# Fusion attention: one maximum over all 1500 keys, key rows loaded instead of transposed

## What was changed

All scores of a pair (four banks) are made before one maximum and one exponential over 1500 keys; the weighted sums of the pair stay in one accumulation, and one division ends them. Key rows are loaded, in another layout of the context, and no longer made by transposes. There are three places for the keys of a pair in place of two; the third takes the room of the next block's weights, whose load moves behind the stage. GpSimd has no part in the stage any more. The old functions (running maximum, rescaling, transposes of key rows, staging of queries) are left out of this cut of the diff.

```diff
@@ -277,11 +276,16 @@
         sq0 = [t.rearrange("p r c -> p (r c)")[:, 0:T].rearrange("p (k t) -> p k t", k=KD) for t in O]
         std_v, std_l = (t.rearrange("p r c -> p (r c)")[:, 0:T] for t in O)
 
-        m_q = [t[:, 0:P].rearrange("p (j q) -> p j q", j=2) for t in pe_q]
-        m_at = [R[:, o:o + NK + CHUNKS * KT * C] for o in (2 * MT * T, 0, NK + CHUNKS * KT * C)]
-        m_ctxT = [[ctxT_all[:, :], m_at[0][:, 0:NK]], [t[:, 0:NK] for t in m_at[1:]]]
-        m_ctxN = [[t.rearrange("p (t c) -> p t c", c=C) for t in ts] for ts in
-                  ([ctxN_all[:, :], m_at[0][:, NK:]], [t[:, NK:] for t in m_at[1:]])]
+        m_at = [(ctxT_all[:, :], ctxN_all[:, :])] + [
+            (t[:, o:o + NK], t[:, o + NK:o + NK + NT * C]) for t, o in
+            ((R, 2 * MT * T), (WA, 0), (WA, NK + NT * C), (R, 0), (R, NK + NT * C))]
+        m_ctxT = [[m_at[2 * n + j][0] for j in range(2)] for n in range(3)]
+        m_ctxN = [[m_at[2 * n + j][1].rearrange("p (t c) -> p t c", c=C) for j in range(2)] for n in range(3)]
+        m_flat = XA[:, :, :].rearrange("p k t -> p (k t)")
+        m_p = [WB[:, o:o + NK] for o in (2 * NT * P, 2 * NT * P + NK)]
+        m_pT = [WB[:, o:o + NT * P].rearrange("p (t q) -> p t q", t=NT) for o in (0, NT * P)]
+        m_o = [WB[:, o:o + C] for o in (2 * NT * P + 2 * NK, 2 * NT * P + 2 * NK + C)]
+        m_scores = psum[:, 0:CHUNKS, 0:CK]
 
         z_p = [t[:, 0:HEADS * S] for t in pe_q] + [t.rearrange("p r c -> p (r c)")[:, 0:HEADS * S] for t in O]
         z_v = [t.rearrange("p (t c) -> p t c", t=NT) for t in
...
@@ -544,7 +496,7 @@
             def chunk(b, c, slot, name):
                 load(ctxT[slot][:, :], a["ctxT"][:, bass.ds(b * NK + c * CK, CK)], name)
                 load(ctxN[slot][0:TK, :, :].rearrange("p t c -> p (t c)"),
-                     a["ctx"][bass.ds((b * CHUNKS + c) * TK, TK), :], name)
+                     a["ctx"][bass.ds(b * TK, TK), bass.ds(c * (KT * C), KT * C)], name)
...
@@ -595,24 +547,35 @@
                 load(x_wv, a["x_wv"][bass.ds(l, 1)].rearrange("o p m -> p (o m)"), "xatt_in")
                 load(x_wo, a["x_wo"][bass.ds(l, 1)].rearrange("o (k p) m -> p (o k) m", p=P), "xatt_in")
 
+            def m_columns(i):
+                for j in range(2):
+                    b = 2 * i + j
+                    load(m_ctxT[i % 3][j], a["ctxT"][:, b * NK:(b + 1) * NK], f"m_columns{i % 3}")
+
+            def m_rows(i):
+                for j in range(2):
+                    b = 2 * i + j
+                    load(m_ctxN[i % 3][j][0:TK].rearrange("k t x -> k (t x)"), a["ctx"][b * TK:(b + 1) * TK, :],
+                         f"m_rows{i % 3}")
+
+            sp.wait_ge(sem("z_pv"), NT * B)
+            for i in range(2):
+                m_columns(i)
+                m_rows(i)
+            emptied(sp, ("down", 1, 1))
+            m_columns(2)
+            m_rows(2)
+            sp.wait_ge(sem("m_scores"), 1)
+            m_columns(3)
+            for i in range(3, HB):
+
+                if i + 1 < HB:
+                    sp.wait_ge(sem("m_scores"), i - 1)
+                    m_columns(i + 1)
+                sp.wait_ge(sem("m_pv"), i - 2)
+                m_rows(i)
+            sp.wait_ge(sem("m_pv"), HB)
             attention_weights(0)
-
-            def two_contexts(b, p):
-
-                for j in range(2):
-                    load(m_ctxT[p][j], a["ctxT"][:, bass.ds((2 * b + j) * NK, NK)], f"m_ctx{p}")
-
-
-            sp.wait_ge(sem("z_pv"), NT * B)
...
@@ -1138,7 +973,39 @@
                     nc.scalar.activation(g, g, ACT.Silu).then_inc(sem("silu"), 1)
             for h in range(2):
                 copy(("q1", h), XA[:, 0, half(h)], scale=float(D) ** -0.5)
-            attention("x1", 0, None)
+            def m_exps(i):
+                act.wait_ge(sem("m_max"), i + 1)
+                if i > 1:
+                    act.wait_ge(sem("m_turned"), PARTS3 * (i - 1))
+                nc.scalar.activation(m_p[i % 2].rearrange("p (c k) -> p c k", c=CHUNKS), m_scores, ACT.Exp,
+                                     bias=nmax_all[:, i % 2:i % 2 + 1], accum_out=lsum_all[:, i % 2:i % 2 + 1])\
+                    .then_inc(sem("m_exp"), 1)
+
+            def m_turned(i, g):
+
+                act.wait_ge(sem("m_turned"), PARTS3 * i + g + 1)
+                if i > 1 and g == 0:
+                    act.wait_ge(sem("m_pv"), i - 1)
+                nc.scalar.activation(m_pT[i % 2][0:TK, 4 * g:4 * g + 4, :],
+                                     bank[4 + (PARTS3 * i + g) % 2][0:TK, :].rearrange("p (t q) -> p t q", t=4),
+                                     ACT.Copy).then_inc(sem("m_pT"), 1)
+
+            def m_back(i):
+                act.wait_ge(sem("m_back"), i + 1)
+                nc.scalar.activation(XB[:, 0, i * PR:(i + 1) * PR].rearrange("p (j s) -> p j s", j=2),
+                                     bank[6 + i % 2][:, C:2 * C].rearrange("p (j q) -> p j q", j=2)[:, :, 0:S],
+                                     ACT.Copy).then_inc(sem("m_kept"), 1)
+
+            m_exps(0)
+            for i in range(HB):
+                m_turned(i, 0)
+                m_turned(i, 1)
+                if i + 1 < HB:
+                    m_exps(i + 1)
+                m_turned(i, 2)
+                if i > 0:
+                    m_back(i - 1)
+            m_back(HB - 1)
...
@@ -1598,7 +1398,33 @@
                 for m in range(KD):
                     add_to_x(("down", h, m), m, h)
 
-            attention("x1", 0, None)
+            def m_maximum(i):
+
+                dve.wait_ge(sem("m_scores"), i + 1)
+                if i > 1:
+                    dve.wait_ge(sem("m_exp"), i - 1)
+                V.tensor_reduce(nmax_all[:, i % 2:i % 2 + 1], m_scores, AX_XY, ALU.max, negate=True)\
+                    .then_inc(sem("m_max"), 1)
+
+            def m_divide(i):
+
+                dve.wait_ge(sem("m_exp"), i + 1)
+                if i > 1:
+                    dve.wait_ge(sem("m_normed"), i - 1)
+                then(V.reciprocal(rl[i % 2][:, 0:1], lsum_all[:, i % 2:i % 2 + 1]))
+                dve.wait_ge(sem("m_pv"), i + 1)
+                if i > 1:
+                    dve.wait_ge(sem("m_back"), i - 1)
+                V.tensor_scalar(m_o[i % 2], bank[6 + i % 2][:, 0:C], rl[i % 2][:, 0:1], None, ALU.mult)\
+                    .then_inc(sem("m_normed"), 1)
+
+            m_maximum(0)
+            for i in range(HB):
+                if i > 0:
+                    m_divide(i - 1)
+                if i + 1 < HB:
+                    m_maximum(i + 1)
+            m_divide(HB - 1)
             for h in range(2):
                 for m in range(KD):
                     emptied(dve, ("mgate", h, m))
...
@@ -2287,7 +1977,62 @@
                 emptied(pe, ("down", h, 1))
                 product(("q1", h), [(m_w[:, k], X[:, k, half(h)]) for k in range(KD)])
             emptied(pe, ("q1", 1))
-            attention("x1", 0, None, None, None)
+
+            def m_scored(i):
+                pe.wait_ge(sem(f"m_columns{i % 3}"), 32 * (i // 3 + 1))
+                if i > 0:
+                    pe.wait_ge(sem("m_exp"), i)
+                for u in range(CHUNKS):
+                    for j in range(2):
+                        at = i * PR + j * S
+                        mm = pe.matmul(bank[u][QP * j:QP * (j + 1), 0:CK], m_flat[:, at:at + QP],
+                                       m_ctxT[i % 3][j][:, u * CK:(u + 1) * CK], start=True, stop=True)
+                mm.then_inc(sem("m_scores"), 1)
+
+            def m_turned(i, g):
+                if g == 0:
+                    pe.wait_ge(sem("m_exp"), i + 1)
+                n = PARTS3 * i + g
+                if n > 1:
+                    pe.wait_ge(sem("m_pT"), n - 1)
+                for k in range(4):
+                    t = 4 * g + k
+                    mm = pe.transpose(bank[4 + n % 2][0:TK, k * P:(k + 1) * P], m_p[i % 2][:, t * TK:(t + 1) * TK], ident)
+                mm.then_inc(sem("m_turned"), 1)
+
+            def m_attended(i, g):
+                if g == 0:
+                    pe.wait_ge(sem(f"m_rows{i % 3}"), 32 * (i // 3 + 1))
+                    if i > 1:
+                        pe.wait_ge(sem("m_kept"), i - 1)
+                pe.wait_ge(sem("m_pT"), PARTS3 * i + g + 1)
+                for t in range(4 * g, 4 * g + 4):
+                    for j in range(2):
+                        q = slice(QP * j, QP * (j + 1))
+                        mm = pe.matmul(bank[6 + i % 2][q, 0:C], m_pT[i % 2][0:TK, t, q], m_ctxN[i % 3][j][0:TK, t, :],
+                                       start=(t == 0), stop=(t == NT - 1))
+                if g == PARTS3 - 1:
+                    mm.then_inc(sem("m_pv"), 1)
+
+            def m_back(i):
+                pe.wait_ge(sem("m_normed"), i + 1)
+                mm = pe.transpose(bank[6 + i % 2][:, C:2 * C], m_o[i % 2], ident)
+                mm.then_inc(sem("m_back"), 1)
+
+            m_scored(0)
+            for i in range(HB):
+                if i + 1 < HB:
```

(231 more changed lines are left out.)

## The computation

```python
memory_proj = jnp.einsum('bme,de->bmd', memory, W_mem)
scores = jnp.einsum('bnd,bmd->bnm', hidden_states, memory_proj) / jnp.sqrt(jnp.float32(D))
attn = jax.nn.softmax(scores, axis=-1)
memory_context = jnp.einsum('bnm,bmd->bnd', attn, memory_proj)
gate_input = jnp.concatenate([hidden_states, memory_context], axis=-1)
gate = jax.nn.sigmoid(jnp.einsum('bnf,df->bnd', gate_input, W_gate) + b_gate)
fused = hidden_states + gate * memory_context
return _rmsnorm(fused, norm_w)
```

## The kernel as it stood

| | before |
|---|---|
| time, median of 3 runs | 1589.75 us (1589.52 to 1590.13) |
| the profiled execution: time, span | 1590.39 us, 1588.6 us |
| TensorE (PE) busy | 1473.9 us, 93% |
| VectorE (DVE) busy | 946.9 us, 60% |
| ScalarE (ACT) busy | 621.6 us, 39% |
| GpSimd (POOL) busy | 539.5 us, 34% |
| loaded and moved by DMA | 82.96 MB, mean 52 GB/s |
| chain that ended last, by engine | PE 79%, DVE 13%, POOL 3%, issue 2%, ACT 2% |

### One profiled run, no edit

One profiled execution on the slowest core, in us unless ns is written; L12 is line 12 of the kernel. 1 busy time (PEld: TensorE's weight loads), 2 busy tenths in 40 slices (PEclk: granted clock), 3 DMA queues, 4 the chain that ended last, 5 costly groups with the idle time before them and its releaser, 6 DMA issues.

```text
span 1588.6 us, 21924 instructions
## 1 busy us (share of the span) xinstructions
PE 1473.9 (93%) x8042; PEld 780.1 (49%) x8043; DVE 946.9 (60%) x1605; ACT 621.6 (39%) x1014; POOL 539.5 (34%) x425
## 2 busy tenths in 40 slices
PE   7889999999999799989988899999999889999998
PEld 3346555555555454456654354554344345554344
DVE  6887666666666163123437577777343767777440
ACT  1253566666666521035542333334122333333131
POOL 1710688888888900000001133332000133333000
PEclk9989999999999999989999899999999999999999
DMA  7001523233232040023211011110031001110000
GB/s 254 1 5 47 145 74 98 60 89 79 69 98 52 9 138 0 0 78 117 77 34 65 0 35 37 36 36 2 2 112 65 0 24 36 36 36 13 2 0 23
DMA packets 42276, 82.96 MB, mean 52 GB/s; under 512 B 6252, under 2 KB 28188, under 8 KB 42156
## 3 DMA queue, kind: packets, MB, share of 16 engines
q1 hardware_dynamic: 42160, 81.48, 17.7%
HBM read 59.31 MB, written 0.97 MB: 38 GB/s over the span
## 4 chain that ended last, share of the span: by engine, by line
PE 79%; DVE 13%; POOL 3%; issue 2%; ACT 2%; DMA 0%; SPq 0%; POOLq 0%; ACTq 0%; DVEq 0%
PE psum L1820 21%; PE psum L2403 8%; PE psum L2061 5%; PE psum L2037 5%; PE psum L2011 4%; PE psum L2344 3%; DVE WBZ L1723 3%; PE psum L1994 3%; PE psum L2211 3%; PE psum L1980 2%; POOL XN L780 2%; PE psum L2375 2%; DVE WA L1463 2%; PE psum L2411 2%; PE psum L2395 2%
## 5 line engine op out<-in xcount | busy, mean ns | idle before, releaser
L1463 DVE TENSOR_REDUCE WA<-psum 112x2 f32<-112x1000 f32 x192 | 229.8, 1200 | 89.9 <-PE psum L2011 89.9
L780 POOL TENSOR_TENSOR XN<-XN,WBZ 125x896 f32<-125x896 f32 x128 | 266.4, 2082 | 16.8 <-POOL XN L780 0.9
L1174 ACT ACTIVATE WA<-psum,y_bias 125x448 f32<-125x448 f32 x192 | 121.1, 633 | 228.0 <-PE psum L2398 227.0
L1008 ACT ACTIVATE WBZ<-psum 125x896 f32<-125x896 f32 x192 | 175.5, 915 | 43.9 <-PE psum L2037 33.7
L2403 PE MATMUL psum<-WA,ctxN 125*128 125x448 f32 x384 | 180.1, 552 | 0.4 <-ACT WA L1174 0.4
L812 POOL TENSOR_TENSOR XN<-const,y_max 112x896 bf16<-112x896 f32 x32 | 53.7, 1679 | 309.3 <-DVE y_max L1710 237.0
L1710 DVE CUSTOM_DVE_ANT_0 XA<-psum,WA 112x375 bf16<-112x375 f32 x240 | 122.6, 540 | 35.1 <-PE psum L2375 35.1
L803 POOL TENSOR_SCALAR ctxT<-ctxT 128x375 f32<-128x375 f32 x32 | 56.1, 1754 | 190.5 <-ACT std L881 188.0
L2037 PE MATMUL psum<-R 100*125 100x224 f16 x768 | 110.7, 266 | 0.0
L1723 DVE RECIPROCAL WBZ<-WBZ 128x224 f32<-128x224 f32 x68 | 105.1, 1548 | 1.2
L2375 PE MATMUL psum<-XB,R 128*112 128x375 f16 x240 | 77.5, 343 | 22.7 <-DVE y_max L1710 22.7
(11 more groups left out here) (266 smaller groups left out, 2565.3 us busy)
## 6 DMA issues: line engine op xcount, KB each, us to landing
R<-WA SPq DMA_DIRECT2D x192, 93.8 KB, 2.2
ctxT<-in_ctxT SPq DMA_DIRECT2D x12, 750.0 KB, 4.3
R<-in_ctxT SPq DMA_DIRECT2D x12, 750.0 KB, 5.4
WA<-in_ctxT SPq DMA_DIRECT2D x8, 750.0 KB, 4.1
ctxT<-in_ctxT SPq DMA_DIRECT2D x32, 187.5 KB
ctxN<-in_ctx SPq DMA_DIRECT2D x32, 187.5 KB
WBZ<-in_x_w SPq DMA_DIRECT2D x4, 1024.0 KB, 6.5
WA<-bias_rows SPq DMA_DIRECT2D x30, 82.0 KB, 3.6
```

The costliest lines, as they stand in the source:

```text
L780: nc.gpsimd.tensor_tensor(z_sum[b % 2][0:TK, :], first[0:TK, :], z_p[t % 4][0:TK, :], ALU.add)\
L1008: nc.scalar.activation(z_p[t % 4][0:TK, :].rearrange("p (k n) -> p k n", k=2), psum[0:TK, s:s + 2, 0:2 * GC], ACT.Exp, scale=float(CHD0) * ...
L1174: nc.scalar.activation(y_pT[t][0:TK, g * HALF:(g + 1) * HALF], bank[2 + u % 3][0:TK, 0:HALF], ACT.Exp, bias=y_bias[0:TK, bass.ds(b * NT + ...
L1463: V.tensor_reduce(z_mx[0:PR, r:r + 3:2, c], psum[0:PR, lo:lo + 2, 0:PC], AX_X, ALU.max)\
```

## Forecast, written ahead of the run

The prediction took a one-buffer score ring as bound, with loading nearly even: 6.6 us per pair, 53 for eight, plus 6 for start and end, plus 4 for waits and clock: stage 63 instead of 127.6, time 1525 us, range 1512 to 1543.

## On the chip

Faster: a run takes 1.3% less time than it did.

| | before | after |
|---|---|---|
| time, median of 4 runs each, same chip | 1589.94 us (1589.52 to 1590.33) | 1568.53 us (1566.96 to 1570.71) |
| ratio after to before, 95% interval | | 0.9866 (0.9849 to 0.9883) |
| span of the profiled execution | 1588.6 us | 1568.9 us |
| fusion attention, first matmul to first matmul of the next stage | 683.89 to 811.52: 127.6 us | 684.71 to 793.19: 108.5 us |

The kernel became 21.4 us faster, 1.3%; 64.6 us had been forecast. The stage explains nearly all of it: it is 19.1 us shorter, and what follows it takes 777.1 us before (1588.6 - 811.52) and 775.7 us after (1568.9 - 793.19).

The account below looks back on a forecast made before the run.

Parts of the forecast that it names:

- 360 GB/s for rows: Loads of the fusion attention: at about 360 GB/s, six pairs' 18.4 MB take 51 us, nearly even with computing.
- way to the other side: Fusion attention: key rows transfer at 130 GB/s instead of 360, stage 145 us, time 1607 us; chance of slower 0.03.
- a time about the same as before: Whole kernel: the outcome that the change leaves the time the same; chance 0.01.
- the removed part: TensorE in the fusion attention: 24 transposes per pair that made key rows go, 5.7 us, all on the path.
- the remaining part: TensorE per pair in the fusion attention: scores 1.48 us, twelve transposes, weighted sums 1.5, one transpose back; about 5.7 us.
- The twelve transposes: TensorE in the fusion attention: transposes of the probabilities, about 2.5 us per pair.
- a ring: Fusion attention, one score buffer: scores, maximum, exponential and third eviction follow one another; 6.6 us per pair, 53 for eight.
- maximum and exponential: Fusion attention, per pair over 1500 keys: maximum 1.8 us, exponential 1.6 us.
- the start and the end: Fusion attention: 6 us added to the eight pairs' 53 us, giving 59 us.
- the 4 us added for the clock: Fusion attention: TensorE waits more and its clock falls in stretches with waits; 4 us added to the stage.
- the next block's weights, loaded only after the stage: Next stage's attention weights, 3 MB: loaded only afterwards, wanted about 39 us later, so they stay hidden.

## Afterwards

### Why the direction was right and the size wrong

**The main cause.** The change makes the stage load 1.5 MB of key rows per pair of sequences, in transfers of 125 partitions, and such a transfer kept only five of the sixteen DMA engines busy: while rows alone were loaded, from 760 to 780 us, the DMA share was 0.32 (5/16 is 0.3125) at 128 GB/s, and the trace has five packets of these loads under way for 17.6 of the 20 us, six for 2.2. TensorE waited 31.5 us of the stage for loads. With the same rows padded to 128 partitions the load ran at a share of 1.01 and 406 GB/s, and the kernel took 1524.76 us instead of 1568.53, with a stage of 65.7 us instead of 108.5. With the key columns loaded in transfers of 125 and 3 partitions as well, in place of one of 128, everything ran at 0.32 and about 130 GB/s, the stage took 150.4 us and the kernel 1610.77. The Trainium skill, in "DMA: Bandwidth & Descriptors", section "Why a DMA increments its semaphore by 16 and not by 1", says that a transfer runs on the largest number of engines up to 16 that divides the size of the outermost dimension on both sides. For 125 that is 5 and for 128 it is 16, and the shares here agree, 0.32 for 125 partitions and 1.01 for 128.

**The step that failed: 360 GB/s for rows.** The forecast read 131 GB/s at a share of 0.36 in the kernel before, scaled it to a full share, and gave that rate to all 18.4 MB: 51 us. But the bytes of that rate were key columns, in transfers of 128 partitions. Half of the bytes to load now are rows of 125 partitions: 9.2 MB at 128 GB/s are 72 us, and the 9.2 MB of columns at 360 are 26; together 98 us, near the 104 us from the first load issued at 681.6 us to the last rows used at 785.5. The share of 0.36 was an average over transfers and pauses (372 to 444 GB/s in the first 2.5 us of that stretch, 33 and less in the 10 us after them); it said nothing of how many engines a transfer of another shape fills. The forecast put nearly all its chances on its own time and on one way to the other side, and gave 0.01 to a time about the same as before; the kernel came out between, 1.3% faster.

**The named way to the other side.** The forecast priced slow rows, 130 GB/s instead of 360, at a stage of 145 us and 1607 us. The mechanism and the rate came true; the price was that of rows and columns both slow (18.4 MB at 130 GB/s are 142 us), and the kernel in which both were of 125 partitions measured nearly that, 150.4 us and 1610.77 us. With the rows alone slow the stage lost only part of its gain.

**TensorE's work: the removed part right, the remaining part too small.** The forecast took eight matmuls in 1.48 us for all scores of a pair and 24 in 1.53 us for all weighted sums. The trace after shows 16 records in 2.70 us and 48 in about 3.0 us for a pair: the rows read were half of a pair's scores and half of its sums. A count over the stage would have told it: 128 records of scores for eight pairs. The twelve transposes took 1.84 us where 2.5 had been estimated. Without waits on loads, in the kernel with padded rows, TensorE needs 7.57 us a pair, not 5.7, and is itself the bound (19.3 of 20 us busy). The forecast had taken 6.6 us a pair, bound by a ring (one pair's scores, their maximum, their exponential and an eviction must end before the next pair can go on); that ring lies inside the 7.57 us. Its maximum and exponential were right (1.72 and 1.51 us, estimated at 1.8 and 1.6). This error cost little: with padded rows the stage took 65.7 us where 63 had been forecast. Eight pairs took 8 us more than forecast, the start and the end about 1 us less, and the 4 us added for the clock were not lost. That this kernel came out at 1524.76 us, as the forecast said for the kernel after, is therefore partly luck.

**The clock.** The forecast added 4 us for waits and a lower clock together. In the measured kernel the granted clock averaged 0.67 to 0.84 in the stretches in which TensorE stood waiting for rows: it stood at the lower of its two levels (0.5, 1.2 GHz in place of 2.4) for 37.5 us of the stage, in six spells, each of which began during a wait for a load or at most 1.3 us after one. The same 32 records of weighted sums took 3.48 us at the end of the stage and 1.97 near its start. The whole stage as one stretch (length, busy time of TensorE, its weight loads, VectorE, ScalarE and GpSimd, granted clock, DMA share, GB/s), in the kernel after and with padded rows:

```profile
684.71:793.19 108.48, 71.82 (x616) 51.56 (x616) 17.13 (x24) 28.50 (x49) 0.34 (x2) 0.83 0.49 165
...
682.45:748.17 65.72, 59.34 (x616) 41.80 (x617) 17.13 (x24) 28.11 (x49) 0.35 (x2) 1.00 0.72 276
```

The stage was 42.8 us longer than with padded rows. TensorE was idle 36.7 us in one and 6.4 in the other, 30.3 us more, and the same 616 records kept it busy 12.5 us longer, at a mean clock of 0.83 instead of 1.00. So about 30 us are waits and about 12 go with the lower clock; no run took the clock away alone.

**What was right.** The transposes, the rescaling and the small steps of the running maximum left the path, and the next block's weights, loaded only after the stage, cost nothing: its first queries begin 37.5 us after the stage's end (830.68 - 793.19), and 38.6 us after it in the kernel before (850.12 - 811.52).

**Not settled.** With the rows split into transfers of 120 and 5 partitions the DMA share was about 1, but the rate was 239 GB/s while such rows were under way, against 406 while columns of 128 partitions were loaded almost alone and with all transfers of 128; a packet took 0.43 us in place of 0.235. That kernel took 1536.05 us, 11 us more than the padded one. The kernel after shows the same where its rows of 125 partitions overlap with columns: packets took 0.36 to 0.43 us on average from 688 to 700 us, and 0.24 where rows were alone. Why packets take longer there was not tried.

### What to carry to other kernels

Before a load is priced by another load's rate, compare the number of partitions: here 125 partitions moved 130 GB/s and 128 moved 406, and three rows of padding for each sequence were worth 44 us. A count that fills nearly all engines is not enough: 120 and 5 partitions gave 32 of these 44 us. A DMA share that stays at one low value (0.32) while an engine waits for the load is the sign of too few DMA engines, not of spare bandwidth. And count a group's records over a stage before a timeline row is taken for all the work of one step.

### What the runs showed of the hardware that was not expected

A full DMA share is not a full rate. With rows in transfers of 120 and 5 partitions the share was 1.07 from 704 to 708 us and the rate 239 GB/s, because a packet of some 6 KB took 0.43 us; with all transfers of 128 partitions the share was 1.01, the rate 406 GB/s, and a packet took 0.23 to 0.25 us.

A load issued behind a slow one is late itself. With the rows of the first three pairs alone loaded, still of 125 partitions, columns of 128 partitions issued behind them at 685.22 us took 21.5 us to land; with those rows of 128 partitions it was 7.1 us.

Issuing was slower behind slow loads. Two transfers of rows took 12.69 us to issue at 748.25 us in the kernel after, and 0.80 us at 726.84 us in the kernel with padded rows.
